# The SSM's convolution kernel is made in the linear attention's stage instead of the experts' stage

## The edit

K is made by a new function `ssm_kernel`, split into 90 beats of which each has mostly one or two VectorE operations. The linear attention has 4 x 29 = 116 steps; from its 20th step on each step is followed by one beat on every engine. K's tiles share buffers (six 128 x 1024 tiles of each of two sets instead of eight, and four small tiles). The weights of K, of the experts and of the keys are loaded by SyncE during the linear attention, and K is stored there, chunk by chunk, 4 x 16 transfers. The experts' stage keeps the sequences and the key projection.

```diff
+        def ssm_kernel(c, ring):
...
+            beats = 12 + 19 * 4 + 2
+            def chunks(n):
+                ch, s = divmod(n - 12, 19)
+                return [(a, b) for a, b in ((ch - 1, s + 19), (ch, s)) if 0 <= a < 4 and b < 21]
+            def made(n):
+                if 4 <= n < 8:
+                    return 0, n - 4
+                ch, s = divmod(n - 12, 19)
+                return (ch + 1, s - 8) if 0 <= ch < 3 and 8 <= s < 12 else (None, 0)
...
+            def tensor(e, n):
+                for ch, s in chunks(n):
+                    if s == 19:
+                        ps, free = ring.take(("s4", ch), (V4, ("kb", ch)))
+                        for sg, k in free:
+                            e.wait_ge(*sg.at(k))
+                        e.wait_ge(*V4.at(("r", ch)))
+                        for d in range(64):
+                            ins = mm(e, ps[0:16, d * 16:d * 16 + 16], BFs[ch % 2]["R"][:, d, :], BFs[ch % 2]["X"][:, d, :], True, True)
+                        ins.then_inc(*M4.up(ch))
...
+                for ch, s in chunks(n):
+                    BF, bf = BFs[ch % 2], flats(ch)
+                    X, EX, U, EU, T, R = (bf[k] for k in ("X", "EX", "U", "EU", "T", "R"))
+                    if s == 0:
...
+                        turns(X, T, ws["q4"])
+                    elif s == 1:
+                        less(T, R, X, C1)
+                    elif s == 2:
+                        less(T, R, R, C2)
+                    elif s == 3:
+                        less(T, R, R, C3)
+                    elif s == 4:
+                        bounded(R, ws["qpi"], ("x", ch))
...
+                    elif s == 8:
+                        e.wait_ge(*V4.now())
+                        turns(U, T, 0.0)
+                    elif s == 9:
+                        less(T, R, U, C1)
+                    elif s == 10:
...
+                    elif s == 13:
+                        size(T, R, ("co", ch))
+                    elif s == 15:
+                        e.wait_ge(*S4.at(("cu", ch)))
+                        e.tensor_tensor(BF["R"][:, :, :], BF["R"][:, :, :], col("w1", ch), ALU.mult).then_inc(*V4.up())
+                    elif s == 16:
+                        e.tensor_tensor(BF["U"][:, :, :], BF["U"][:, :, :], col("w2", ch), ALU.mult).then_inc(*V4.up())
+                    elif s == 17:
+                        e.wait_ge(*V4.now())
+                        e.tensor_tensor(R, R, U, ALU.add).then_inc(*V4.up())
+                    elif s == 18:
+                        e.wait_ge(*V4.now())
+                        e.wait_ge(*S4.at(("eu", ch)))
+                        e.tensor_tensor(R, R, EU, ALU.mult).then_inc(*V4.up(("r", ch)))
+                    elif s == 20:
+                        e.wait_ge(*M4.at(ch))
+                        e.tensor_copy(rows16(ch), ring.at(("s4", ch))[0:16, :].rearrange("a (d b) -> a b d", b=16)).then_inc(*V4.up(("kb", ch)))
...
+            def gpsimd(e, n):
+                ch, i = made(n)
+                if ch is not None:
+                    to, of, l = (("X", "pi", "lv"), ("EX", "pr", "lv"), ("U", "pi", "lu"), ("EU", "pr", "lu"))[i]
...
+                    e.tensor_tensor(BFs[ch % 2][to][:, :, :], col(of, ch), row(l), ALU.mult).then_inc(*G4.up((ch, i)))
+            def sync(e):
+                load(e, "s4d", t_s4, W4)
...
+            def store(e):
+                for ch in range(4):
+                    e.wait_ge(*V4.at(("kb", ch)))
+                    for a in range(16):
+                        e.dma_start(KL[16 * (a % 8):16 * (a % 8) + 16, a // 8, ch * 64:ch * 64 + 64], rows16(ch)[a:a + 1, :, :]).then_inc(*KLD[ch].up("kl" if a == 15 else None))
...
+        def stage_hla(c, x1a, t_moe):
+            ssm = ssm_kernel(c, ring)
+            late = len(order) - ssm["beats"] - 6
...
-                for b, s in order:
+                for n, (b, s) in enumerate(order):
...
+                    if n >= late:
+                        ssm["tensor"](e, n - late)
...
             def sync(e):
-                pass
+                ssm["sync"](e)
+                load(e, "x1a", x1a[0], LA)
+                load(e, "moe", t_moe, LW)
+                ssm["store"](e)
...
-        def stage_moe(c, x1a):
-            t_moe, w = pack(c, "moe")
+        def stage_moe(c, x1a, w):
...
-            order = woven([15, 15, s4_steps, 4], depth=4)
+            M, V, S, NP, GZ = sig("moe_product"), sig("moe_vector"), sig("moe_inter"), sig("moe_root"), sig("moe_zero")
+            order = woven([15, 15, 4], depth=3)
...
-                    elif k == 2:
-                        out_ += [("s4d", *p) for p in s4_parts(s)]
-                    elif s < 4:
+                    else:
...
-                    elif kind == "s4d" and at[0] == "store":
-                        e.wait_ge(*V4.at(("kb", 3)))
-                        for a in range(16):
-                            e.dma_start(KL[16 * (a % 8):16 * (a % 8) + 16, a // 8, :], Kb[a:a + 1, :, :]).then_inc(*KLD.up("kl" if a == 15 else None))
...
-            stages.append(stage_moe(c, x1a))
+        with ExitStack() as both:
+            t_moe, moe = pack(both, "moe")
+            with ExitStack() as c:
+                stages.append(stage_hla(c, x1a, t_moe))
+            with ExitStack() as c:
+                stages.append(stage_moe(c, x1a, moe))
         CS = sbt(ctx, "CS", [128, 2 * NB, 192])
```

More of the change, by code:

```diff
@@ L754, in stage_x0, with col, row, flats @@
             return dict(tensor=tensor, vector=vector, scalar=scalar, gpsimd=gpsimd, sync=sync, slots=(ring, side))
-        def stage_hla(c):
+        def ssm_kernel(c, ring):
+            t_s4, ws = pack(c, "s4d")
+            BFs = [{k: sbt(c, f"zb{i}_" + k, [128, 64, 16]) for k in ("X", "EX", "U", "EU", "T", "R")} for i in range(2)]
+            Z = {k: sbt(c, "z_" + k, [128, 256]) for k in ("pr", "pi", "w1", "w2")}
+            z = {k: v[:, :] for k, v in Z.items()}
+            for k, home, i in (("dt", "X", 0), ("er", "X", 1), ("co", "X", 2), ("si", "X", 3), ("t0", "EX", 0), ("t1", "EX", 1), ("nr", "EX", 2),
+                               ("ni", "EX", 3), ("cr", "U", 0), ("ci", "U", 1), ("den", "U", 2), ("dr", "U", 3), ("di", "EU", 0)):
+                z[k] = BFs[1][home][:, 16 * i:16 * i + 16, :].rearrange("p a b -> p (a b)")
+            V4, S4, G4, M4, W4 = sig("s4d_vector"), sig("s4d_function"), sig("s4d_outer"), sig("s4d_kernel"), dsig("w_s4d")
+            beats = 12 + 19 * 4 + 2
[7 more added lines that the diff above has]
+                return (ch + 1, s - 8) if 0 <= ch < 3 and 8 <= s < 12 else (None, 0)
+            def col(name, ch):
+                return Z[name][:, ch * 64:ch * 64 + 64].rearrange("p (d o) -> p d o", o=1).broadcast_to([128, 64, 16])
+            def row(name):
+                return ws[name].rearrange("p (o l) -> p o l", o=1).broadcast_to([128, 64, 16])
+            def flats(ch):
+                return {k: v[:, :, :].rearrange("p a b -> p (a b)") for k, v in BFs[ch % 2].items()}
+            def rows16(ch):
+                return flats(ch)["T"][0:16, :].rearrange("a (b d) -> a b d", b=16)
+            def tensor(e, n):
[8 more added lines that the diff above has]
+                        ins.then_inc(*M4.up(ch))
+            def scalar(e, n):
+                if n == 0:
+                    e.wait_ge(*W4.at("s4d"))
+                    e.activation(z["dt"], ws["ldt"], ACT.Exp).then_inc(*S4.up("dt"))
+                elif n == 2:
+                    e.wait_ge(*V4.at("pr"))
+                    e.activation(z["er"], z["pr"], ACT.Exp).then_inc(*S4.up("er"))
+                elif n == 4:
+                    e.wait_ge(*V4.at("co"))
+                    e.activation(z["si"], z["t1"], ACT.Sin).then_inc(*S4.up("si"))
+                    e.activation(z["co"], z["t0"], ACT.Sin, bias=ws["hpi"], scale=-1.0).then_inc(*S4.up("co"))
+                for ch, s in chunks(n):
+                    bf = flats(ch)
+                    if s == 1:
+                        e.wait_ge(*G4.at((ch, 3)))
+                        e.activation(bf["EX"], bf["EX"], ACT.Exp).then_inc(*S4.up(("ex", ch)))
+                        e.activation(bf["EU"], bf["EU"], ACT.Exp).then_inc(*S4.up(("eu", ch)))
+                    elif s == 5:
+                        e.wait_ge(*V4.at(("x", ch)))
+                        e.activation(bf["X"], bf["R"], ACT.Sin).then_inc(*S4.up(("sx", ch)))
+                    elif s == 13:
+                        e.wait_ge(*V4.at(("co", ch)))
+                        e.activation(bf["U"], bf["R"], ACT.Sin).then_inc(*S4.up(("su", ch)))
+                        e.wait_ge(*S4.at(("su", ch)))
+                        e.activation(bf["R"], bf["T"], ACT.Sin, bias=ws["hpi"], scale=-1.0).then_inc(*S4.up(("cu", ch)))
+            def vector(e, n):
+                def turns(x, tb, add):
+                    e.tensor_scalar(tb, x, INV2PI, add, ALU.mult, ALU.add).then_inc(*V4.up())
+                    e.wait_ge(*V4.now())
```

(156 more changed lines are left out.)

79 lines of the change are left out of this document (2 added, 77 removed).

## The program it belongs to

```python
x = x + xattn(layernorm(x), ctx)          # 16 heads, 4096 keys
x = x + hla(layernorm(x))                 # linear attention: o_t = q_t (S_K C_QV - G), decay 0.99
x = x + moe(layernorm(x))                 # top 1 of 8 experts: relu(x wi + lora_e) wo
x = x + xattn_ssm(layernorm(x), ctx, ...) # top-32 attention, film, then y = conv(x, K) + x D_skip
x = x + attn(layernorm(x))
x = x + mxfp4_linear(layernorm(x))
# K, from weights only: 256 channels d, 64 states n, 256 positions l
dtA = exp(log_dt)[:, None] * (A_re + 1j * A_im)
dC = C * (exp(dtA) - 1.0) / A
K = 2.0 * einsum('dn,dnl->dl', dC, exp(dtA[:, :, None] * arange(256))).real
```

## Where the time went without the edit

| | before |
|---|---|
| median of 3 runs | 2551.12 us (2549.68 to 2567.69) |
| the profiled execution's time | 2549.98 us |
| span of its trace | 2546.9 us |
| busy: PE / DVE / ACT / POOL | 1984.4 / 1326.2 / 1067.0 / 805.7 us |
| granted TensorE clock, mean | 0.849 of full speed |
| last 166 us of the linear attention | 1015 to 1181 us |
| experts' stage and the opening of the next | 1181 to 1397 us |

### Its profile

The page is one execution under the profiler, slowest core; times in us unless marked ns, Lnnn a source line. Parts: engine busy times, 40 slices in busy tenths (PEclk is TensorE's granted clock), DMA queues, the critical chain, the costliest instruction groups (busy, mean ns, idle before and its releaser), DMA issues.

```text
span 2546.9 us, 34648 instructions
## 1 busy us (share of the span) xinstructions
PE 1984.4 (78%) x13644; PEld 1198.9 (47%) x13644; DVE 1326.2 (52%) x3034; ACT 1067.0 (42%) x1276; POOL 805.7 (32%) x711
## 2 busy tenths in 40 slices
PE   5589998998999998886754787777876567767862
PEld 3334543454455445554643244544544445655651
DVE  3231322222132202644776769979799564466677
ACT  0157556645755782121322445455455111105140
POOL 6145226313431300000321257757777022110001
PEclk8799999999999999998876557776877788889995
DMA  8746556556765540002000011212212320000000
GB/s 143 131 91 104 101 107 91 96 99 108 96 120 88 78 89 1 2 1 88 22 1 12 1 57 51 70 55 63 81 45 96 99 98 0 1 1 1 1 1 17
DMA packets 95620, 153.03 MB, mean 60 GB/s; under 512 B 18448, under 2 KB 69584, under 8 KB 88656
## 3 DMA queue, kind: packets, MB, share of 16 engines
q1 hardware_dynamic: 61072, 84.38, 14.6%
q0 software_dynamic: 13056, 28.05, 9.3%
q10 hardware_dynamic: 21312, 38.17, 5.5%
HBM read 95.04 MB, written 1.05 MB: 38 GB/s over the span
## 4 chain that ended last, share of the span: by engine, by line
PE 59%; DVE 25%; ACT 5%; issue 4%; DMA 3%; POOL 2%; ACTq 2%; DVEq 0%; POOLq 0%; SPq 0%
PE R L112 38%; PE B L112 20%; DVE PM L1619 5%; DVE CA L1577 4%; DMA CT<-in_ctxT 2%; ACT PM L1504 2%; ACTq L657 1%; PE B L178 1%; DVE CA L1589 1%; DVE T L1591 1%; DVE RC L2109 1%; ACT P L503 1%; POOL KST L714 1%; DVE zb_r L1173 1%; POOL LNrs L200 1%
## 5 line engine op out<-in xcount | busy, mean ns | idle before, releaser
L503 ACT ACTIVATE P<-R 128x1024 f32<-128x1024 f32 x512 | 515.7, 1024 | 262.8 <-PE R L112 241.1
L112 PE MATMUL R<-QS,KST 100*128 100x256 bf16 x2048 | 317.8, 280 | 22.6 <-ACT P L503 10.5
L112 PEld LDWEIGHTS R<-QS,KST 100*128 100x128 bf16 x2048 | 176.1, 99 | 224.4 <-issue 173.3
L116 ACT ACTIVATE SC<-R 128x1024 f32<-128x1024 f32 x128 | 129.6, 1024 | 239.3 <-PE R L112 129.2
L200 POOL TENSOR_TENSOR LNrs<-LNve,pk_const 128x2 f32<-128x2 f32 x36 | 25.3, 703 | 638.5 <-DVE LNve L196 638.5
L1577 DVE MAX8 CA<-SC 128x8 f32<-128x128 f32 x1024 | 203.1, 276 | 15.7 <-ACT SC L116 14.8
L112 PE MATMUL R<-OV,QT 32*128 32x512 f32 x512 | 190.1, 831 | 0.0
L1692 POOL TENSOR_TENSOR ACC<-ACC,PM 128x4096 f32<-128x4096 f32 x21 | 186.2, 8865 | 1.7
L112 PE MATMUL B<-P,VP 128*32 128x256 f32 x2048 | 168.7, 402 | 5.3 <-issue 3.2
L1619 DVE SCALAR_TENSOR_TENSOR PM<-SC,T,PM 128x4096 f32<-128x4096 f32 x32 | 149.2, 4698 | 39.3 <-ACT AT L116 20.2
L533 DVE CAST OV<-RT 128x512 bf16<-128x512 f32 x64 | 29.8, 465 | 262.1 <-ACT RT L116 222.4
(11 more groups left out here) (360 smaller groups left out, 3693.8 us busy)
## 6 DMA issues: line engine op xcount, KB each, us to landing
CT<-in_ctxT ACTq DMA_DIRECT2D x96, 384.0 KB, 3.6
KST<-OV SPq DMA_DIRECT2D x192, 128.0 KB, 6.3
KST<-OV POOLq DMA_DIRECT2D x192, 128.0 KB, 10.3
CN<-in_ctxn SPq DMA_DIRECT2D x64, 384.0 KB, 3.3
CT<-in_ctxT SPq DMA_DIRECT2D x64, 192.0 KB, 2.4
pk_a<-in_pk_a SPq DMA_DIRECT2D x1, 4168.0 KB, 19.7
pk_x1c<-in_pk_x1c SPq DMA_DIRECT2D x1, 2948.0 KB, 10.2
OV<-in_pk_x1b SPq DMA_DIRECT2D x1, 2944.5 KB, 10.4
```

Of the source, the lines that this page charges most:

```text
L112: return e.matmul(o, l, r, start=st, stop=sp, skip_group_check=True)
L116: return e.activation(o, i, ACT.Copy)
L503: e.activation(P[kt % 3][:, :], ring.at(("s", p, kt))[:, :], ACT.Exp).then_inc(*EX.up((p, kt)))
```

## On the chip

Slower: a run takes 0.53% more time than it did.

The changed kernel takes 2567.34 us (median of 42 runs, 2545.01 to 2586.71) against 2550.11 us of the kernel before (42 runs, 2539.23 to 2580.11). The ratio is 1.0053, 95% interval 1.0036 to 1.0069: slower, by about 13.5 us. The ratios, here and in the experiments, leave out a few disturbed executions. The profiled execution took 2576.22 us, its span is 2573.5 us, with a mean granted clock of 0.837.

The account below looks back on a forecast made before the run. VectorE was taken to bound the experts' stage and, once full, the linear attention. 59 us more there less 73 saved in the experts gives 14 us faster, about 2537 us, range 2508 to 2565.

Parts of the forecast that it names:

- What moves: About 119 us of VectorE's operations on K leave the experts' stage for the linear attention.
- What the experts give back: The experts' stretch of 216 us becomes about 143, a gain of 73 us, 10 of it from K's store.
- What the linear attention takes on: VectorE's 94 us there and K's 119 make 213, about 225 with places left empty: 59 us more than 166.
- the empty places: In the linear attention, places where few beats fit, at the second pair's start and stage's end: 213 us becomes 225.
- The operations beside GpSimd: In the linear attention GpSimd's products run beside VectorE's work as before; the fear was slow operations hitting the masks too.
- The other side: VectorE's in-order queue holds up the masks: linear attention grows 90 us, experts give back only 65, time 2576 us.

## Review

### Why the prediction was wrong

The prediction was 2537 us, 14 us faster, from 73 us saved in the experts' stage and 59 us paid in the linear attention. The kernel became slower, 2567.34 us against 2550.11 (ratio 1.0053, 1.0036 to 1.0069).

**The main cause.** VectorE's operations on K stand in the same in-order queue as the masks (the products of heads times a causal mask) for which TensorE waits in the linear attention, and that stage pays for most of their time: it grew from 202.5 to 288.3 us (+85.8) while VectorE's busy time there grew by 117.6 us (102.2 to 219.8). The experts' stage gave back 76.6 us (207.1 to 130.5). With VectorE's part of the beats (the pieces into which the making of K is split) alone, the other engines' parts cut to almost nothing, the linear attention still took 271.1 us, so about 68.6 of the 85.8 us come with VectorE's own operations. Without GpSimd's products but with everything else it took 274.8 us, so about 13.5 us come from operations of VectorE that wait beside those products. The last 3.7 us, for the functions, their table loads and the small matrix products, are no more than the spread between profiles.

**What moves: right.** About 119 us of VectorE's time was to move; its busy time rose by 117.6 us. Of these, 6.4 us are not K's: the normalisation XN took 1121 instead of 411 ns on average, and 410 again without GpSimd's products.

**What the experts give back: right.** A gain of 73 us was forecast, 10 of it from the store of K; the stage fell by 76.6 us, and the wait for the next stage's first load from 12.59 to 2.36 us, since the 10 us of store issue now lie before the experts.

**What the linear attention takes on: the step that failed.** The prediction said that 94 us of VectorE's work there and 119 us of K make a full VectorE of 213 us, "and with the places that stay empty about 225", which leaves 12 us empty. That VectorE would be nearly full was right; the empty places are the term that was mis-sized. From the 42nd us of the stage on, about where the beats begin, VectorE was busy 209.1 us, but the stretch took 247.0 us: 37.9 us stayed empty, 26 more than forecast, and the stretch was 22 us longer than 225. The other 5 us of the miss (85.8 against 59) come from the 166 us that the prediction took for the stretch before, which was 161.2. The empty places lie in the two woven pairs (7.8 and 13.4 us), at the second pair's start (9.9) and at the end (6.8); 31.0 of the 37.9 us are waits for a product of TensorE, 18.6 of them before masks.

In the same stretch VectorE had idled 69.6 us before; the beats filled 31.7 of them, where the prediction filled 60 of 72. That idle time was room only in part: 40.6 us of it were waits for TensorE's next product before a mask, and TensorE in turn waits for the mask. A beat after the mask delays the next mask, and TensorE's waits for the masks A and Bm, between the first beat and the last, went from 21.5 to 52.8 us, one of 9.42 us. Waits of TensorE (us, times, the longest), two rows of before and two of after:

```profile
PE R L112 <- DVE Bm L921: 15.8, 14, 1.1
PE R L112 <- DVE A L921: 5.7, 14, 0.4
PE R L112 <- DVE A L1155: 30.5, 11, 9.4
PE R L112 <- DVE Bm L1155: 22.3, 13, 2.7
```

**How far VectorE's time alone sets the stage.** Not fully. VectorE's 209.1 us would have stretched the 161.2 us by 47.9 even without an empty place; the other 37.9 us of the growth are its idle time. With VectorE's operations on K's chunks cut to a sixteenth of their columns its work in the stage fell by 63.0 us, the stage only by 36.2, to 252.1 us. VectorE then idled 95.3 us, so the turns between the engines are part of the stage's length. But it also still had 54.6 us more to do than before the change, so how the remaining 49.7 us over 202.5 divide between that work and the turns is open. TensorE's granted clock in the stage fell as well, from 0.98 to 0.84, while it was busy 215.4 of 288.3 us instead of 171.7 of 202.5; what this costs by itself no run isolated. With VectorE's work as it was, it cannot be more than the 37.9 us in which VectorE was idle.

**The operations beside GpSimd: right in the sum, not in the fear.** The prediction let GpSimd's products run beside "as before". They cost 13.5 us of the stage, but its 119 us were measured beside the same products in the experts' stage and already held such slow operations (the angles' first subtraction took 1628 ns on average there, 1502 ns after the move and 1222 ns without the products). Its other side feared that they would slow the masks, and they did not: 946 to 949 ns after, 951 before. Timeline of the changed kernel, GpSimd and VectorE:

```profile
1158.12 2.91 POOL L970 TENSOR_TENSOR zb_EX<-z_pr,pk_s4d 128x1024 f32<-128x1024 f32 x1
1159.28 2.84 DVE L840 SCALAR_TENSOR_TENSOR zb_R<-zb_T,zb_R 128x1024 f32<-128x1024 f32 x1
1160.99 2.91 POOL L970 TENSOR_TENSOR zb_U<-z_pi,pk_s4d 128x1024 f32<-128x1024 f32 x1
1162.04 1.81 DVE L1155 TENSOR_TENSOR A<-R,OV 128x768 f32<-128x768 f32 x2
1163.77 1.22 DVE L840 SCALAR_TENSOR_TENSOR zb_R<-zb_T,zb_R 128x1024 f32<-128x1024 f32 x1
1163.87 2.91 POOL L970 TENSOR_TENSOR zb_EU<-z_pr,pk_s4d 128x1024 f32<-128x1024 f32 x1
```

Two masks ran in 1.81 us beside a product; the angle operation on two SBUF tiles took 2.84 us where it met a product under way, and 1.22 us where it started 0.1 us ahead of one, which then took 2.91 instead of 1.93 us. The Trainium skill, SBUF — State Buffer, section "Who interferes with whom", says that VectorE and GpSimd share one pair of ports under an exclusive lock, which a VectorE instruction with two SBUF inputs needs and one with at most one SBUF input, outside the two-port modes, does not. The trace agrees: the mask reads one PSUM and one SBUF tile. The normalisation XN reads one SBUF tile too and was slowed all the same; whether it ran in such a mode no run shows.

**The other side.** The sentence on it, 90 us more in the linear attention because the queue in order holds up the masks, names the mechanism that happened, with 85.8 us, though the masks themselves were not slowed. Its other half, that the experts would give back only 65 us, did not come.

**What stays open.** The two stages of the change sum to +9.2 us in the one profile of each kernel, the lower end of the 9 to 18 us that the interval allows. The cross attention's first stage, whose program is unchanged, took 657.1 us before and 660.5 to 688.8 us in the seven profiles with the change or a part of it. Its first 49 us are the same to 0.05 us; then its first exponent comes 1.4 us later, since ScalarE now enters with another function table and loads one (1.28 us). The Trainium skill, ScalarE: Activation LUTs, section "What ACT_TABLE_LOAD costs", gives about 1283 ns for the load itself, which the trace shows, and 2.66 us for a whole switch with its drain, of which only 1.4 us appear here as delay. With an exponent run beforehand, and the beats begun at step 6, the stage took 661.2 us and the kernel 0.9982 of the one before (0.9965 to 1.0000); without that exponent 688.8 us and 1.0007 (0.9979 to 1.0035). The intervals overlap, and two profiles with the table load also lie at 660.5 and 666.6 us. The kernel before varies as widely without any change: two of its executions took 2539.26 us at a mean granted clock of 0.851 and 2567.01 us at 0.843. Whether the change lengthens this stage, or TensorE's granted clock there merely falls differently in each execution, is not decided.

### What to carry to other kernels

Idle time of an engine that takes turns with another is only in part room for more work: before filling it, look at what ends each wait, and ask whether the partner in turn waits for this engine. Here 117.6 us of work found 31.8 us of room in 100.3 us of idle time, and the rest lengthened the stage. Part of the room lay where the partner was busy for long, before the first mask: beginning the beats 14 steps earlier, with one number changed, took 17.3 us off the stage (288.3 to 271.0 us).

### What was not expected of the hardware

- An operation of VectorE on 64 columns took 1.85 to 2.03 us beside a GpSimd product of 1.93 us, against 0.21 us alone: what costs there is the product's length, not the operation's. With full-size operations the products added 19.5 us to VectorE's busy time in the stage.
- TensorE's granted clock in the linear attention fell from a mean of 0.98 to 0.84 once it stood waiting between masks (0.75 in the first woven pair, where it was busy 53.14 of 87.40 us). The records show its two levels, 1.2 and 2.4 GHz, in turn. Filling the waits with products raised it to 0.96 and made the stage longer, 314.1 us.
- The same instructions of the cross attention's first stage (but for one table load) took 657 to 689 us in eight profiles, with VectorE busy 517.56 to 523.75 us and TensorE 480.33 to 521.54 us, at a mean granted clock of 0.66 to 0.69.
